# Moving the query and key tail of a tile ahead of the attention core in a fused FFN, attention, FFN kernel

## What was changed

One call moves up by two lines. The tail of tile j is now emitted before the attention core of tile j-2. No instruction is added, removed or altered; on ACT, DVE and SP the tail's instructions stand ahead of the attention core's. PE has no instruction in the tail, so its own order stays.

```diff
         for j in range(1, NT):
             emit_qkv(j)
+            emit_qkv_tail(j)
             if QT0 <= j - 2 <= QT1:
                 emit_attn_core(j - 2)
-            emit_qkv_tail(j)
             if j + 1 < NT:
                 emit_ln2(j + 1)
```

## What the kernel has to compute

```python
x = x + 0.5 * ffn(layernorm(x))
x = x + attn(layernorm(x))
x = x + 0.5 * ffn(layernorm(x))

def attn(x):                        # 16 heads of 64, window of 128 to each side
    q, k, v = split(x @ Wqkv + bqkv)
    q, k = apply_rope(q), apply_rope(k)
    scores = einsum('bhqd,bhkd->bhqk', q, k) / 8 + sliding_window_mask
    return einsum('bhqk,bhkd->bqhd', softmax(scores), v) @ Wo + bo

def ffn(x):                         # x_prev is x moved by one position
    xr = mu_r * x + (1 - mu_r) * x_prev
    xk = mu_k * x + (1 - mu_k) * x_prev
    return sigmoid(xr @ Wr.T) * (square(relu(xk @ Wk.T)) @ Wv.T)
```

## Where the time went without the edit

| | before |
|---|---|
| time, median of 2 runs | 1687.48 us (1673.57 to 1701.39) |
| the profiled execution's own time | 1672.11 us |
| its span, slowest core | 1670.6 us |
| spans of the 8 cores | 1641.2 to 1670.6 us |
| PE busy, whole span | 1000.6 us (60%) |
| DVE busy, whole span | 612.7 us (37%) |
| ACT busy, whole span | 495.9 us (30%) |
| PE idle before L601 (q, k, v projections), put down to the transpose of the layer norm | 270.1 us over 19 tiles |
| SP's transpose issues (L137) on the chain that ended last | 5% of the span |

### Its profile

How to read it: one execution, slowest core, us unless ns; L and a number is a source line. 1 busy time by engine, 2 the same in 40 slices (tenths; PEclk the granted TensorE clock), 3 DMA queues, 4 the chain that set the end, 5 groups by cost and what they waited for, 6 DMA issues and landing times.

```text
span 1670.6 us, 18625 instructions; the slowest of 8 cores (1641.2 to 1670.6 us)
## 1 busy us (share of the span) xinstructions
PE 1000.6 (60%) x4645; PEld 419.6 (25%) x4645; DVE 612.7 (37%) x1674; ACT 495.9 (30%) x1054; POOL 38.4 (2%) x71
## 2 busy tenths in 40 slices
PE   0066833867734457772777777776766253777666
PEld 0022311322311123330333333333322121332222
DVE  1074403455302234330444433333333335444542
ACT  0133311323112233330333333333333123243231
POOL 1000000000100000000000000000000010000000
PEclk9998765797756667775777777777777566888878
DMA  9914495322361312198222212222222632333221
GB/s 157 193 32 114 98 117 113 89 76 70 112 228 32 63 39 40 48 121 133 64 55 60 46 50 52 64 57 51 51 51 51 195 98 83 84 101 89 63 75 65
DMA packets 224373, 141.16 MB, mean 84 GB/s; under 512 B 195472, under 2 KB 197648, under 8 KB 224080
## 3 DMA queue, kind: packets, MB, share of 16 engines
q0 software_dynamic: 16592, 50.08, 15.4%
q1 hardware_dynamic: 193088, 48.25, 15.1%
q10 hardware_dynamic: 14592, 41.63, 7.4%
HBM read 86.47 MB, written 39.85 MB: 76 GB/s over the span
## 4 chain that ended last, share of the span: by engine, by line
PE 35%; DVE 22%; DMA 18%; issue 9%; ACT 7%; SPq 5%; ACTq 2%; DVEq 1%; POOL 0%; POOLq 0%
PE pb L601 15%; DMA ln_fm_s<-ln_tm 7%; PE pb L401 6%; PE pb L709 6%; SPq L137 5%; DMA ln2fm_s<-ln_tm 4%; PE pb L736 4%; DVE xkm_s L346 3%; DVE xrm_s L341 3%; DVE attn_tm_s L767 3%; DMA kfm_s<-kpre_s 3%; PE pb L606 2%; ACT qsq L207 2%; PE pb L369 2%; DVE ln_tm L234 2%
## 5 line engine op out<-in xcount | busy, mean ns | idle before, releaser
L601 PE MATMUL pb<-warena,ln2fm_s 128*128 128x512 f16 x912 | 256.7, 432 | 270.1 <-DMA ln2fm_s<-ln_tm 270.1
L401 PE MATMUL pb<-warena,kfm_s 128*128 128x512 f16 x560 | 163.7, 459 | 163.1 <-DMA kfm_s<-kpre_s 159.9
L723 DVE TENSOR_TENSOR probsT_s<-probsT_s,gates_sb 128x256 bf16<-128x256 bf16 x272 | 79.5, 292 | 447.0 <-ACT probsT_s L718 407.4
L369 PE MATMUL pb<-warena,xrm_s 128*128 128x512 f16 x560 | 141.8, 412 | 118.8 <-DVE stats L211 53.3
L601 PEld LDWEIGHTS pb<-warena,ln2fm_s 128*128 128x128 f16 x912 | 87.9, 106 | 405.4 <-issue 347.9
L718 ACT ACTIVATE probsT_s<-pb 128x384 bf16<-128x384 f32 x272 | 131.4, 490 | 70.2 <-PE pb L709 61.9
L709 PE MATMUL pb<-qpl_s,kpl_s 65*128 65x128 f16 x816 | 116.1, 275 | 48.9 <-DMA kpl_s<-kaug_s 29.1
L369 PE MATMUL pb<-warena,xkm_s 128*128 128x512 f16 x560 | 134.9, 397 | 0.0
L401 PEld LDWEIGHTS pb<-warena,kfm_s 128*128 128x128 f16 x560 | 62.3, 113 | 261.6 <-issue 233.9
L379 ACT ACTIVATE r_sb_s<-pb 128x512 f16<-128x512 f32 x70 | 38.6, 595 | 277.4 <-DVE xr_sb L414 138.3
L204 ACT ACTIVATE ln_tm<-xr_sb 128x1024 f16<-128x1024 f32 x56 | 58.9, 1052 | 188.5 <-issue 63.9
(11 more groups left out here) (82 smaller groups left out, 809.6 us busy)
## 6 DMA issues: line engine op xcount, KB each, us to landing
xr_sb<-xscr POOLq DMA_DIRECT2D x36, 512.0 KB, 4.0
xr_sb<-x ACTq DMA_DIRECT2D x20, 512.0 KB, 5.7
xscr<-xr_sb ACTq DMA_DIRECT2D x19, 512.0 KB, 3.0
xscr<-xr_sb POOLq DMA_DIRECT2D x17, 512.0 KB, 3.0
out<-xr_sb ACTq DMA_DIRECT2D x16, 512.0 KB, 2.6
wqkv<-wqkv POOLq DMA_DIRECT2D x1, 6144.0 KB, 61.4
warena<-wqkv ACTq DMA_DIRECT2D x3, 2048.0 KB, 29.2
warena<-ffn ACTq DMA_DIRECT2D x3, 2048.0 KB, 20.2
```

The costliest lines, as they stand in the source:

```text
L369: t.matmul(pb[bk][:, :], xm[:, gp, c, 128 * ti:128 * (ti + 1)], warena[:, c, woff + 512 * js:woff + 512 * (js + 1)], start=(c == 0), stop= ...
L401: P.op("t", lambda t, bk=bk, c=c, pp=pp, js=js: t.matmul(pb[bk][:, :], kfm[:, pp, c, :], warena[:, c, 2 * DM + 512 * js:2 * DM + 512 * (js ...
L601: P.op("t", lambda t, bk=bk, c=c, par=par, js=js: t.matmul(pb[bk][:, :], ln2fm[:, par, c, :], warena[:, c, 512 * js:512 * (js + 1)], start ...
L723: P.op("v", lambda v, hp=hp, gi=gi: v.tensor_tensor(AP(probsT, hp * 384, [[4 * 384, 128], [256, 2], [1, 128]]), AP(probsT, hp * 384, [[4 * ...
```

## Measured

New time over old: 0.9828, so faster.

| | before | after |
|---|---|---|
| time, median | 1673.13 us (10 runs) | 1642.67 us (11 runs) |
| ratio of after to before, 95% interval | | 0.9828 [0.979, 0.9865] |
| the profiled execution's own time | 1672.11 us | 1656.67 us |
| PE idle before L601 on core 2, put down to the layer norm's transpose (19 tiles) | 270.1 us | 166.8 us |

The kernel became 1.7% faster, about 29 us. The prediction was 1677 us with a range from 1655 to 1700; the time lies outside, on the fast side.

A forecast was written before the change was run, and what follows sets the result against it. No engine was taken as full; each attention tile is a serial chain. A loss of some 11 us over 16 iterations less 7 us of clock gain made plus 4 us: from the profiled 1672 us to 1677 us, range 1655 to 1700.

The forecast's parts named there:

- one steady tile, a loss of 0.7 us: Attention stage, one tile: loses 7.3 us at the next attention, gains 6.6 us before the projections, net plus 0.7 us.
- a loss of 11 us: The steady tile's plus 0.7 us taken over 16 iterations, j = 4 to 19: some 11 us.
- the layer norm's transpose was to come 6.6 us sooner: End of tile: DVE's 6.7 us tail goes, the transpose moves from 914.25 to about 907.6, projections start some 6.6 us sooner.
- the first mask multiplication was to come 7.3 us later: Next attention: the tail follows v's last eviction, so DVE is free at about 941.7 instead of 934.41, 7.3 us later.
- The path only changes places: Whole attention stage: all terms sum to plus 4 us, counted as nothing.
- the rival by which the new pause inside attention lowers the clock there: Inside attention: all heads stay at the lower clock, 2 us a tile more, about 1708 us; slower by over 2%: chance 0.09.
- the tile's sum: Steady tile: 7.3 us lost, 6.6 us gained, less a third of the up to 1.3 us from PE's clock.
- The clock's return: First projection matmuls after PE's shorter pause: up to 1.3 us a tile, 21 us in all; a third counted, 7 us.
- within 2%: Whole kernel: the time changes by no more than 2% either way; chance 0.81.

## Review

### Why the prediction was wrong

**Main cause of the measured outcome.** About two thirds of the gain come from a single place, the end of the attention stage. In the old order the two DMA transposes of the last tile's q and k were issued right behind the reload of 6 MB of FFN weights; the transpose of the keys took 15.0 us to land instead of 5.5 without the reload, SP was held 11.03 and 11.79 us by the two issues, and PE stood 29.1 us before the last attention core. In the new order the transposes are issued more than 10 us before the reload, land in 4.4 and 4.6 us while the core before still runs, and PE doesn't wait for them. With the new order in that one iteration alone the kernel took 1646.4 us against 1663.6 (0.9885); with the old order everywhere and the reload left out it took 1642.8 us (0.9877), and PE's wait was 10.6 us. So of the 29.1 us 18.5 were contention with the reload. The other 10.6 were the tail and its transposes one after the other, and the new order wins back only part of them, since it makes the attention core before the last some 7 us later; the stretch from the last layer norm's transpose to the last stage fell by 20 us in all (103.1 to 83.0, medians over the cores).

**The step that failed.** The prediction worked out one steady tile, a loss of 0.7 us, and added it up "over 16 iterations (j = 4 to 19)" to a loss of 11 us; for the end of the stage it had no term of its own, which puts it at nothing. The last iteration is not like the others. No layer norm follows it, and the next attention core needs its transposes at once, so there the tail and its transposes were themselves the path; and it is the one iteration in which the weight reload runs. There the change was worth a gain of about 20 us, and not a loss of 0.7. The order of the calls shows both points, and a single wait of 29.1 us for the transpose of the keys stood in the profile of the kernel before; the rows that the sum was built on come from the middle of the stage.

**What held.** In the steady tile the tail of q and k leaves the end of the tile, where PE waits for the layer norm's transpose, and comes back before the next attention core. This mechanism was right, and nearly all of its numbers: the layer norm's transpose was to come 6.6 us sooner after the attention core and came 6.46 us sooner (12.93 to 6.47 us behind the last copy); the first mask multiplication was to come 7.3 us later and came 7.15 us later (0.55 to 7.70 us behind the eviction). The net of the two is plus 0.69 us, as forecast (0.7). "The path only changes places" is what the steady tile does. Of the rival by which the new pause inside attention lowers the clock there and costs 2 us a tile, the cost did not come: the granted clock in the core was 0.50 where it had been 0.58, but from the first mask multiplication to the last copy the core took 11.42 us, against 11.47 before.

**What was mis-sized there.** Two smaller terms turned the tile's sum from plus 0.3 to minus 0.55 us. The clock's return was counted at 0.44 us a tile; in the tile read here, projections and evictions took 16.04 us before and 15.34 after, 0.70 less. And the layer norm's transpose, which now has no transposes of q and k just ahead of it on SP, led to the first matmul after 3.08 us instead of 3.57; this 0.49 us wasn't in the sum. With the new order in all iterations but the last the kernel gained 0.58% [0.32, 0.85], some 10 us. The tile read here gained less than most: over the ten tiles from 9 to 19 the gain is 0.6 to 0.8 us a tile (medians over the cores), and after pauses between 3.12 and 4.01 us their first eight matmuls took anything from 1.89 to 3.56 us in the kernel after. That the tiles' small gain comes from these two terms is read from one tile's rows; no run took them apart.

**The chances.** Most of the chance was given to "within 2%", and 1.7% lies there, but by luck: a small loss had been worked out, and the gain came from a place that was not in the sum. The range failed also as a ratio: its low end was 0.990 of the profiled 1672 us, and 0.9828 [0.979, 0.9865] was measured.

### What to carry to other kernels

A per-tile sum holds for the middle of a loop. Before it is multiplied by the number of iterations, the first and the last of them want a look of their own: what follows them, what else is being loaded there, and the longest single wait in the trace of that stretch. Here the small transfers that the next step needs belonged ahead of the bulk load, and the bulk load over work that needs no transfer: the same reload that cost some 18 us next to two transposes cost at most a few microseconds under an attention core. Moving the reload itself behind the transposes, with the old order kept, would be the direct test of that; no run tried it.

A wait that goes is not yet a gain. Of the 29.1 us that PE no longer waits, some 7 came back one attention core earlier.

### What was not expected of the hardware

- A DMA transpose issued beside a bulk load can hold the issuing engine too: SP took 11.03 and 11.79 us to issue the two transposes of q and k during the reload, and 1.84 and 3.42 without it. The transpose of the attention output, half their size, did not hold it: in the kernel after it took SP 1.68 us beside the reload, though it landed only after 16.7 us.
- The last tile was not the only place of this kind. When GpSimd's queue converts the FFN weights from float32 to float16, the transposes of tile 7 run beside it: SP was held 25.02 us by one of them in the kernel before, and 21.95 and 21.05 us by the two in the kernel after. PE then waited 36.8 and 30.9 us before the next projections, but the stretch from tile 7 to tile 8 took 66.9 us before and 68.7 after (medians over the cores), so no gain shows there, in a stretch that scatters by 5 us between kernels. This is read from the traces; no run left the conversion out.
- The granted clock sometimes survives the shorter pause before the projections. In the kernel after, PE's timeline has these two tiles:

```profile
912.68 1.89 PE L601 MATMUL pb<-warena,ln2fm_s 128*128 128x512 f16 x8 [3.12 <-DMA ln2fm_s<-ln_tm]
...
955.42 3.46 PE L601 MATMUL pb<-warena,ln2fm_s 128*128 128x512 f16 x8 [3.97 <-DMA ln2fm_s<-ln_tm]
```

  The first eight matmuls took 1.89 us in one tile and 3.46 in the next, at a granted clock of 1.00 and 0.53, the higher and nearly the lower of its two levels (2.4 and 1.2 GHz). Tiles with the early return are 42.7 us apart in the layer norm's transposes (909.61 to 952.34), the next pair 44.2 (952.34 to 996.52). In the kernel before, after a pause of 10.20 us, these eight matmuls took 3.57 us at a granted clock of 0.50.
